# Output stage of a two-layer convolution kernel: 128-column transposes, evictions split by partition half, stores queued ahead of loads

## What was changed

`hs` is laid out as (half, pair, 256 columns), where the half is that of the image's rows of blocks (blocks 0 to 7, 8 to 15). A tile of the output stage now takes block e and block e+8, so that one transpose takes 128 columns: 64 pairs of both. A step has 4 transposes in place of 8; each `pT` is one bank. ScalarE evicts the partitions of the first block, and VectorE those of the second, in two instructions each of 64 partitions x 256 elements (before: two of 64 x 512, both on ScalarE). There are four `pT`, three `hT`, four `pO` and six `x1t` buffers; transposes run two steps ahead. SyncE issues four loads first, then for each tile the store and behind it the load of tile t+4, which waits for the store of tile t-2. In layer 1 the instructions that read and write `hs` go over two pieces of 256 columns. The scale of the eviction is an immediate.

```diff
@@ -937,8 +936,8 @@
         rc, nmc = sb("rstd_x1c", [C, B]), sb("nmr_x1c", [C, B])
         NC = CORNER * CORNER
 
-        xc, xq = (flat(hs[0:CORNER, PAIRS - i * 7:PAIRS - i * 7 + 7, :])[:, 0:B * CORNER * C].rearrange("p (b w c) -> p b w c", b=B, w=CORNER)
-                  for i in (1, 2))
+        xc, xq = (flat(hs[0:CORNER, i, PAIRS - 14:PAIRS, :])[:, 0:B * CORNER * C].rearrange("p (b w c) -> p b w c", b=B, w=CORNER)
+                  for i in (1, 0))
         cn = sb("cn", [C, CORNER, CORNER, B])
         acc, c1, c2 = (sb(n, [C, TAPS, TAPS, B]) for n in ("acc", "c1", "c2"))
         NPS = 6
@@ -1090,12 +1089,15 @@
                 if i and q - LEAD in vars_at:
                     variance(vars_at[q - LEAD])
 
+        def halves(ap):
+            return ap.rearrange("p (a n) -> p a n", a=2)
+
         def sig(act, q):
             n, k = divmod(q + 1, NB)
             act.wait_ge(bt_done, 2 * (q + 1))
             if n >= 2:
                 act.wait_ge(hs_done, logged(n - 2)[-1] + 1)
-            act.activation(sn[n % 2][:, k, :], hs[:, q, :], ACT.Sigmoid, scale=-1.0).then_inc(s_done, 1)
+            act.activation(halves(sn[n % 2][:, k, :]), hs[:, :, q, :], ACT.Sigmoid, scale=-1.0).then_inc(s_done, 1)
 
         @block.scalar
         def _(act):
@@ -1217,7 +1219,7 @@
 
                 for q in logged(n):
                     v.wait_ge(ln_done, n + 1 if n < LAST else q - (LAST * NB - 1) + LAST + 1)
-                    tsc(hs[:, q, :], hs[:, q, :], -1.0, sn[n % 2][:, (q + 1) % NB, :], ALU.mult, ALU.min).then_inc(hs_done, 1)
+                    tsc(hs[:, :, q, :], hs[:, :, q, :], -1.0, halves(sn[n % 2][:, (q + 1) % NB, :]), ALU.mult, ALU.min).then_inc(hs_done, 1)
 
             def coefficients(i):
 
@@ -1248,7 +1250,7 @@
                 for i in range(2):
                     lo = i * HR
                     v.wait_ge(z_done, 2 * q + i + 1)
-                    tts(hs[lo:lo + HR, q, :], zt[q % 2][lo:lo + HR, :], pC[(2 * q + i) % NPS][lo:lo + HR, :], ALU.mult).then_inc(bt_done, 1)
+                    tts(hs[lo:lo + HR, :, q, :], halves(zt[q % 2][lo:lo + HR, :]), halves(pC[(2 * q + i) % NPS][lo:lo + HR, :]), ALU.mult).then_inc(bt_done, 1)
                 for g in counts.get(q, ()):
                     count(g)
                 if q in means_at:
@@ -1293,7 +1295,10 @@
     TILES = BLK // RB * B
     KQ = 4
     STEPS = K // KQ
-    NX = 4
+    NX = 6
+    AHEAD = 2
+    NT, NH, NO = 4, 3, 4
+    SCALE, BIAS = -(1.0 - 2.0 ** -8), 1e-6 * (1.0 - 2.0 ** -8)
     with ExitStack() as ctx:
         def sb(name, shape, dt=F32):
             return ctx.enter_context(nc.sbuf_tensor(name, shape, dt))
@@ -1302,108 +1307,122 @@
             return ctx.enter_context(nc.semaphore(name))
 
         xt = [sb(f"x1t{i}", [P, K, C]) for i in range(NX)]
-        hT = [sb(f"hT{i}", [P, KQ, RB, HR]) for i in range(2)]
-        pT = [ctx.enter_context(nc.psum_tensor(f"dT{i}", [P, RB, KQ, P], F32)) for i in range(2)]
-        pO = [ctx.enter_context(nc.psum_tensor(f"dO{i}", [P, KQ, C], F32)) for i in range(2)]
+        hT = [sb(f"hT{i}", [P, KQ, RB, HR]) for i in range(NH)]
+        pT = [ctx.enter_context(nc.psum_tensor(f"dT{i}", [P, KQ, P], F32)) for i in range(NT)]
+        pO = [ctx.enter_context(nc.psum_tensor(f"dO{i}", [P, KQ, C], F32)) for i in range(NO)]
         x_in, y_out = ([sem(f"{n}{i}") for i in range(NX)] for n in ("x1_in", "y_out"))
-        pe_T, pe_O, a_done, c_done, v_done, p_done = (sem(n) for n in ("pe_T", "pe_O", "da_done", "dc_done", "dv_done", "dp_done"))
+        pe_T, pe_O, a_done, e_done, c_done, v_done, p_done = (
+            sem(n) for n in ("pe_T", "pe_O", "da_done", "de_done", "dc_done", "dv_done", "dp_done"))
         block = ctx.enter_context(nc.Block())
 
-        def rows(t):
+        def rows(ap, t):
+
             b, e = divmod(t, BLK // RB)
-            return b, e, slice(e * RB * OH, (e + 1) * RB * OH)
+            return dram(ap[b], e * OH * R * K * C, [H // RB * R * K * C, RB], [K * C, HR], [1, K * C])
 
         corners = {}
         for t in range(TILES):
-            b, e, _ = rows(t)
+            b, e = divmod(t, BLK // RB)
             for st in range(STEPS):
                 found = []
                 for blk, o0, no, i0 in ((0, 0, EDGE + 1, EDGE), (BLK - 1, OH - EDGE, EDGE, 0)):
                     for k, r0, nr, j0 in ((0, 0, EDGE + 1, EDGE), (K - 1, R - EDGE, EDGE, 0)):
-                        if blk // RB == e and k // KQ == st:
-                            found.append((blk % RB, o0, no, i0, k % KQ, r0, nr, j0, b))
+                        if blk % (BLK // RB) == e and k // KQ == st:
+                            found.append((blk // (BLK // RB), o0, no, i0, k % KQ, r0, nr, j0, b))
                 corners[t * STEPS + st] = found
         fixed = [0]
         for n in range(TILES * STEPS):
             fixed.append(fixed[-1] + len(corners[n]))
+
+        def moved(n, blk, par):
+
+            return (hT[n % NH][par * PAIRS:(par + 1) * PAIRS, :, blk, :],
+                    pT[n % NT][blk * PAIRS:(blk + 1) * PAIRS, :, par * HR:(par + 1) * HR])
 
         @block.sync
         def _(sp):
             def load(t):
                 if t >= NX:
                     sp.wait_ge(y_out[t % NX], 16 * (t // NX))
-                b, _, h = rows(t)
-                sp.dma_start(xt[t % NX][:, :, :], x1n[b, h].rearrange("h r k c -> (h r) k c")).then_inc(x_in[t % NX], 16)
-
-            for t in range(NX - 1):
+                sp.dma_start(xt[t % NX][:, :, :].rearrange("p k c -> p (k c)"), rows(x1n, t)).then_inc(x_in[t % NX], 16)
+
+            for t in range(NX - AHEAD):
                 load(t)
             for t in range(TILES):
-                if t + NX - 1 < TILES:
-                    load(t + NX - 1)
-                b, _, h = rows(t)
                 sp.wait_ge(v_done, (t + 1) * STEPS)
-                sp.dma_start(y[b, h].rearrange("h r k c -> (h r) k c"), xt[t % NX][:, :, :]).then_inc(y_out[t % NX], 16)
+                sp.dma_start(rows(y, t), xt[t % NX][:, :, :].rearrange("p k c -> p (k c)")).then_inc(y_out[t % NX], 16)
+                if t + NX - AHEAD < TILES:
+                    load(t + NX - AHEAD)
             for i in range(NX):
-                sp.wait_ge(y_out[i], 16 * (TILES // NX))
+                sp.wait_ge(y_out[i], 16 * len(range(i, TILES, NX)))
 
         @block.tensor
         def _(pe):
             def turn(n):
                 t, st = divmod(n, STEPS)
-                b, e, _ = rows(t)
-                if n >= 2:
-                    pe.wait_ge(a_done, 2 * (n - 1))
-                for blk in range(RB):
-                    for k in range(KQ):
-                        col = ((e * RB + blk) * B + b) * K + st * KQ + k
-                        last = pe.transpose(pT[n % 2][0:PAIRS, blk, k, :], hs[:, :, col], s["ident"][:, :])
+                b, e = divmod(t, BLK // RB)
+                if n >= NT:
+                    pe.wait_ge(a_done, 2 * (n - NT + 1))
+                    pe.wait_ge(e_done, 2 * (n - NT + 1))
+                for k in range(KQ):
+                    col = (e * B + b) * K + st * KQ + k
+                    both = hs[:, :, :, col].rearrange("p e q -> p (e q)")
+                    last = pe.transpose(pT[n % NT][:, k, :], both, s["ident"][:, :])
                 last.then_inc(pe_T, 1)
 
             def product(n):
-                if n >= 2:
-                    pe.wait_ge(v_done, n - 1)
+                if n >= NO:
+                    pe.wait_ge(v_done, n - NO + 1)
                 pe.wait_ge(a_done, 2 * (n + 1))
+                pe.wait_ge(e_done, 2 * (n + 1))
                 if fixed[n + 1] > fixed[n]:
                     pe.wait_ge(c_done, fixed[n + 1])
                 for k in range(KQ):
-                    last = pe.matmul(pO[n % 2][:, k, :], flat(hT[n % 2][:, k, :, :]), s["wout"][:, :], start=True, stop=True)
+                    last = pe.matmul(pO[n % NO][:, k, :], flat(hT[n % NH][:, k, :, :]), s["wout"][:, :], start=True, stop=True)
                 last.then_inc(pe_O, 1)
 
             turn(0)
+            turn(1)
             for n in range(TILES * STEPS):
-                if n + 1 < TILES * STEPS:
-                    turn(n + 1)
+                if n + 2 < TILES * STEPS:
+                    turn(n + 2)
                 product(n)
 
         @block.scalar
         def _(act):
             for n in range(TILES * STEPS):
                 act.wait_ge(pe_T, n + 1)
-                if n >= 2:
-                    act.wait_ge(pe_O, n - 1)
+                if n >= NH:
+                    act.wait_ge(pe_O, n - NH + 1)
                 for par in range(2):
-
-                    act.activation(hT[n % 2][par * PAIRS:(par + 1) * PAIRS, :, :, :].rearrange("p k e m -> p e k m"),
-                                   pT[n % 2][0:PAIRS, :, :, par * HR:(par + 1) * HR], ACT.Identity,
-                                   bias=s["bias_o"][0:PAIRS, :], scale=s["scale_o"][0:PAIRS, :]).then_inc(a_done, 1)
+                    dst, src = moved(n, 0, par)
```

(28 more changed lines are left out.)

## The computation

```python
x = x + L0_conv(groupnorm(x))            # layer 0, x is (16, 128, 128, 128) float32
# layer 1
x_f = fft2(groupnorm(x))                 # convolutions with 7x7 kernels
gate_A, gate_B = sigmoid(ifft(gA_f * x_f)), sigmoid(ifft(gB_f * x_f))
a_t = ifft(A_f) * gate_A                 # zero outside of a 7x7 patch in the corner
b_t = ifft(B_f * x_f) * gate_B
h_final = heinsen_scan(a_t, b_t, T=8)    # away from the corner a function of b_t alone
x = x + h_final @ W_out + b_out          # W_out is 128 x 128
```

## Where the time went without the edit

| | us |
|---|---|
| median of 3 executions | 1255.66 (1253.23 to 1280.88) |
| span of the profiled execution, slowest core (core 3) | 1263.2 |
| spans of the 8 cores in it | 1230.9 to 1263.2 |

### Its profile

How to read it: one execution, slowest core, us unless ns; L and a number is a source line. 1 busy time by engine, 2 the same in 40 slices (tenths; PEclk the granted TensorE clock), 3 DMA queues, 4 the chain that set the end, 5 groups by cost and what they waited for, 6 DMA issues and landing times. The chain is left out here.

```text
span 1263.2 us, 12830 instructions; the slowest of 8 cores (1230.9 to 1263.2 us)
## 1 busy us (share of the span) xinstructions
PE 944.7 (75%) x4424; PEld 647.3 (51%) x4424; DVE 937.9 (74%) x1166; ACT 855.5 (68%) x994; POOL 722.4 (57%) x451
## 2 busy tenths in 40 slices
PE   3856042988888788888888885256888799969995
PEld 2534032666566566666666664122433344449995
DVE  2668935999999999999999998034667758953332
ACT  1657842777787778777877783124767678878784
POOL 0255638578778777877787773023434445528544
PEclk9866556799999999999999998668989999989998
DMA  6788893335455364526445330499999997636767
GB/s 187 233 249 281 282 315 92 71 92 158 125 155 138 103 195 122 165 87 191 125 122 163 112 104 34 143 211 234 220 225 234 233 200 175 146 142 226 218 222 260
DMA packets 128367, 220.76 MB, mean 175 GB/s; under 512 B 4996, under 2 KB 98206, under 8 KB 120350
## 3 DMA queue, kind: packets, MB, share of 16 engines
q1 hardware_dynamic: 128302, 219.94, 63.5%
HBM read 147.83 MB, written 72.09 MB: 174 GB/s over the span
## 5 line engine op out<-in xcount | busy, mean ns | idle before, releaser
L1080 PE MATMUL pC<-xn,tp 112*128 112x512 f32 x512 | 237.5, 620 | 34.9 <-DMA tp<-in_taps 33.4
L1286 POOL TENSOR_SCALAR xn<-xg,rstd_x,nmr_x 112x1024 f32<-112x1024 f32 (+1 forms) x128 | 121.3, 967 | 213.4 <-DMA xg<-x 95.8
L1080 PEld LDWEIGHTS pC<-xn,tp 112*128 112x128 f32 x512 | 98.5, 197 | 163.2 <-issue 114.7
L886 POOL TENSOR_TENSOR fa<-fi,stage 128x1024 f32<-128x1024 f32 x32 | 75.5, 2360 | 150.8 <-ACT fi L714 133.7
L618 PE MATMUL pZ<-first,xnT 128*128 128x256 f32 x512 | 138.4, 395 | 0.0
L726 ACT ACTIVATE ot<-pZ 128x1024 f32<-128x1024 f32 x32 | 62.8, 1962 | 108.9 <-PE pZ L633 98.9
L1415 POOL TENSOR_TENSOR x1t<-x1t,b_o 128x512 f32<-128x512 f32 x64 | 80.5, 1294 | 72.9 <-DMA x1t<-x1n 72.9
L1386 ACT ACTIVATE hT<-dT,bias_o,scale_o 64x512 f32<-64x512 f32 x128 | 100.2, 783 | 30.6 <-PE dT L1359 28.8
L618 PEld LDWEIGHTS pZ<-first,xnT 128*128 128x128 f32 x512 | 102.0, 199 | 24.2 <-issue 2.8
L652 PE MATMUL pZ<-av,kept 128*128 128x512 f32 x128 | 71.6, 642 | 52.5 <-ACT fi L714 45.4
L1132 ACT ACTIVATE zt<-pC 64x512 f32<-64x512 f32 x128 | 75.7, 592 | 45.5 <-PE pC L1080 43.2
(11 more groups left out here) (154 smaller groups left out, 2462.8 us busy)
## 6 DMA issues: line engine op xcount, KB each, us to landing
xg<-x SPq DMA_DIRECT2D x32, 896.0 KB, 11.3
stage<-in_x SPq DMA_DIRECT2D x8, 2048.0 KB, 10.9
stage<-in_x SPq DMA_DIRECT2D x16, 1024.0 KB, 7.1
stage<-btabs SPq DMA_DIRECT2D x64, 256.0 KB, 8.2
x<-ot SPq DMA_DIRECT2D x8, 2048.0 KB
x1t<-x1n SPq DMA_DIRECT2D x16, 1024.0 KB, 7.0
out_y<-x1t SPq DMA_DIRECT2D x16, 1024.0 KB, 9.0
xs<-x SPq DMA_DIRECT2D x29, 512.0 KB, 9.4
```

Source lines behind the costliest of these rows:

```text
L886: g.tensor_tensor(w2c(fa[par][:, :]), f, pair(tables[:, 0, :]), ALU.mult).then_inc(p_done, 1)
L1080: last = pe.matmul(pC[c % NPS][:, :], tp[g % NTP][:, cc, dist, :], xn[g % 2][:, cc, :, :, dist:dist + K], start=dist == 0, stop=dist == 1)
L1286: p.tensor_scalar(view(dst[:, 0, 0, b, to:to + 1], [B * (K + 1), BLK], [BLK * B * (K + 1), CG], [1, k1 - k0]), src[:, :, b, :, k0:k1], rst ...
```

## Timing with the edit

New time over old: 1.3891, so slower.

The kernel became slower: 1740.07 us median (1736.8 to 1743.82, 4 runs) for 1254.45 us of the kernel before in the same series, a ratio of 1.3891 (95% interval 1.3835 to 1.3946). The profiled execution's span is 1742.0 us on its slowest core, and all cores lie between 1719.9 and 1742.0 us. Some executions, whatever the kernel, run longer with the cores of one die at a lower clock: ratios and intervals leave them out and medians don't, and the profile of the kernel before (1263.2 us, die medians 1256.3 and 1236.9 us) leans that way.

The account below looks back on a forecast made before the run. Engines (99 us) and transfers (102 to 108 us) were taken to bound the output stage nearly alike; with 3 us of start and 6 us for the last store it takes about 113 us for 140, 27 us less: 1230 us, range 1216 to 1245.

Parts of the forecast that it names:

- The transfers need 102 to 108 us, at 310 to 330 GB/s: Output stage: 16 loads and 16 stores, 33.5 MB, need 102 to 108 us at rates scaled from the old queue's.
- The strongest way to the other side: Output step stays at 1.85 us through VectorE and cross-core contention, layer 1 costs 5 us more: 1258 us; no own chance.
- TensorE falls from 1.86 us to 1.5 us a step: Output stage: four wider transposes at 0.5 us beside about 1.0 us of products give 1.5 us a step.
- VectorE needs about 1.45 us a step: Output stage: a 688 ns addition plus two evictions of 256 elements at 0.35 to 0.4 us each.
- The forecast's sum: Output stage: the engines need 64 steps of 1.55 us, 99 us.
- ScalarE's evictions fall to about 0.45 us: Output stage: ScalarE's two evictions a step fall from 783 ns to about 0.45 us each.
- The start costs 3 us and the last store 6 us, so the stage takes 113 us for 140: Output stage: some 3 us of start and 6 us for the last store included, about 113 us for 140.
- the 27 us forecast: Output stage: the saving claimed for the change, about 113 us in place of 140, 27 us less.
- the range forecast: Whole kernel: 1216 to 1245 us around the predicted 1230 us.
- Layer 1 costs nothing more: Layer 1: its instructions only see two-piece access patterns, priced at nothing.

## Review

### Why the prediction was wrong

The main cause: the tile of the new kernel joins two stretches of 64 rows in one transfer, so that the access pattern in DRAM begins with a count of 2, and each of the 32 transfers of 1 MB in the output stage ran on 2 of the core's 16 DMA engines, at 53 to 54 GB/s with a DMA share (the mean busy share of the 16 engines) of 12.5%. Two packets were in transfer at once for 97% of the time, and a packet of 8 KB took 309 ns in the median, as before the change. 33.5 MB at 54 GB/s are 621 us; the part of the kernel behind the last write of the state took 637.2 us for 146.8 us. With each transfer issued as two of 64 rows and all else as in the change, the kernel took 1236.2 us in place of 1740.07 us. With each transfer taking 4 separate stretches of 32 rows the share was 25.2% and the time 1442.65 us; with 16 stretches of 8 rows it was 90.6% and 1242.54 us (both move the same bytes, but pair the rows with the wrong pixels of the product).

The Trainium skill, in DMA: Bandwidth & Descriptors, section "Why a DMA increments its semaphore by 16 and not by 1", states that the number of engines is the largest up to 16 that divides the slowest dimension above 1 of both access patterns, as the instruction carries it. The traces agree at all three counts (12.5%, 25.2%, 90.6%). The words "as the instruction carries it" also fit what was measured on the kernel before: the same 128 consecutive rows written as 2 x 64 still took 1248.09 us, at a share of 0.70.

Point by point:

- **The transfers need 102 to 108 us, at 310 to 330 GB/s.** This step failed. The rate was scaled from the old transfers, as if all 16 engines would work on the new ones too. With 2 engines the rate was 54 GB/s. The step would have held with the pattern in order: in the kernel with two transfers of 64 rows the rate was 306 to 336 GB/s from 1135 to 1195 us, at a share of 0.97 to 1.02.
- **The strongest way to the other side was an evicting VectorE, contention and a dearer layer 1, for 1258 us.** The direction was weighed, at 0.04 for slower by over 2%, but not this mechanism. None of the three named makes up the loss: VectorE waited 453.0 us ahead of its additions, the DMA engines were 87.5% idle, and layer 1's product into the two pieces of `hs` took 686 ns as before.
- **TensorE falls from 1.86 us to 1.5 us a step.** It came out: in the kernel after, once VectorE had run out of additions, the transposes of successive steps started 1.47 and 1.52 us apart, so TensorE no longer bounds, though by little. In the kernel with two transfers of 64 rows, four transposes with 128 columns took 0.75 us from first to last where eight with 64 took 1.04 us (they overlap the products, which took 1.13 us). The step took 1.63 to 1.65 us, set by VectorE, which was busy for 18.75 of 20 us from 1135 to 1155 us and did not wait there.
- **VectorE needs about 1.45 us a step.** Mis-sized: the evictions took 428 ns each and not 0.35 to 0.4 us, and with about 0.09 us between instructions the step is 1.64 us. The forecast's sum took 1.55 us a step, a little over both engines and without a working for it. Over 64 steps 1.64 us are 105 us where 99 us was forecast.
- **ScalarE's evictions fall to about 0.45 us.** They took 471 ns in place of 783 ns.
- **The start costs 3 us and the last store 6 us, so the stage takes 113 us for 140.** The start was mis-sized. With two transfers of 64 rows the first addition came 9.8 us after the first transposes (6.4 us in the kernel before), as the first load took 7.94 us; the 64 additions then began over 106.5 us, and 7.5 us were left behind the start of the last one. That is 123.7 us. The saving is not the 27 us forecast: from the first transposes to the end, the median of the eight cores was 137.8 us before and 123.6 us here, 14 us less. By the times of whole kernels it was 1.18% (0.4 to 1.95%), or 15 us. The 1236.2 us lie within the range forecast, but its stage was 11 us longer than the sum.
- **Layer 1 costs nothing more.** It came out: its writes of the state in two pieces took 686 ns each, as in one piece before.

So the idea of the change is worth some 15 us (5 to 24 by the interval), and one access pattern in it costs about 504 us (1740.07 less 1236.2).

### What to carry to other kernels

When a change regroups the rows of a transfer, look at the slowest level of its access pattern in DRAM, not only at bytes and run length: with a count of 2 or 4 there, the whole transfer ran on that many engines. Two transfers of 64 rows did what one of 2 x 64 could not. In a profile the mark is a flat rate at a DMA share of count/16 (12.5% for 2, 25.2% for 4), with issues that take as long as the transfer (19.4 us for 1 MB on 2 engines, 9.5 us on 4, for 0.3 to 0.4 us in the kernel before).

### What the runs showed that was not expected

- Two engines reached 26.8 GB/s each, and 16 did not reach eight times that: with all 16 busy the rate was 306 to 336 GB/s with loads and stores mixed, about 20 GB/s an engine. It isn't the number of engines alone: the first loads of the stage in the kernel before, which read consecutive rows, ran at 388 and 431 GB/s in two slices of 4.35 us, 24 and 27 GB/s an engine.
- A pattern of 2 x 64 over consecutive rows behaved as 128 rows (1248.09 us), and the same counts over separate stretches did not (1740.07 us). So the pattern in the source alone does not tell how many engines a transfer gets. That the levels are folded into one where they can be is the likely reason, and not shown.
- The first loads of the stage ran at 215 to 228 GB/s, with all 16 engines busy, in the kernel with 16 stretches, and the kernel with two transfers of 64 rows began alike. A packet of 8 KB took 594 and 609 ns on average there, and 315 ns in the first loads of the kernel before. All three issue the loads of four tiles at once, and no store before the first has landed, so the stretches far apart are the suspect; no run changes them alone, and the cause is open. It is part of the dearer start.
- With the engines starved, the granted clock fell from 1.00 to between 0.54 and 0.65 in the output stage of the kernel after, between full speed (2.4 GHz) and half (1.2 GHz), and a product record took 354 ns on average for 283 ns. TensorE was idle for 57% and more of each stretch looked at there (20.76 us busy of 48 in the busiest). With two transfers of 64 rows the clock was 1.00 from 1135 to 1215 us, so the fall is an effect of the wait for loads, not a cause of it.
